# Moving expert-number columns, GpSimd clears, gated weights and the load of expert 3 around the start of a routed feed-forward block

## The edit

Expert numbers of the second wave (tiles 17 and up) are kept from column 24 on instead of 17 on. In the last two attention units (30 and 31) GpSimd does the clears ahead of the modulation of rows 26 and 27; the two `gate_weights` steps and `add_const(28)` stand behind the five first gathers. The token list's matmuls (`find_tokens`) and the step of ScalarE that feeds them stand one step earlier in unit 31. The last three transfers of expert 2's weights are issued at the start of unit 31, and the first two transfers of expert 3's weights wait until the first gather has landed.

```diff
+def column(j):
+    return j if j < WAVE_A else j - WAVE_A + 8 * ((WAVE_A + 7) // 8)
...
             for U in range(NU):
+                if U == NU - 1:
+                    home_free(AHEAD - 1)
+                    for n in range(1, CHUNKS):
+                        load_weights(AHEAD - 1, n, w_in[AHEAD - 1])
...
-                if U > FAST:
+                if FAST < U < NU - 1:
                     n = 3 * (U - FAST - 1)
...
                 if U == NU - 1:
-                    load_weights(AHEAD - 1, CHUNKS - 2, w_in[AHEAD - 1])
-                    load_weights(AHEAD - 1, CHUNKS - 1, w_in[AHEAD - 1])
...
                     sp.wait_ge(w_in[AHEAD - 1], 16 * CHUNKS)
                     sp.sem_inc(w_ready, 1)
+                    sp.wait_ge(slot_loaded[0], 16)
                     for g in range(AHEAD * CHUNKS, AHEAD * CHUNKS + 2):
                         load_on(g)
...
             clear_future(U, 1)
             row_power(26)
             row_hat(26)
+            clear_future(U, 2)
             low_piece(2 * U)
-            gate_weights(B - 1, 0)
+            clear_future(U, 3)
             row_modulate(26)
-            clear_future(U, 2)
             row_power(27)
-            clear_future(U, 3)
             row_hat(27)
 
             U = FAST + 4
             low_piece(2 * U - 1)
+            clear_future(U, 0)
             row_modulate(27)
-            clear_future(U, 0)
-            add_const(28)
             clear_future(U, 1)
             low_piece(2 * U)
-            gate_weights(B - 1, 1)
             clear_future(U, 2)
             clear_future(U, 3)
...
             for j in range(2, NB):
                 fetch(j)
-            for X in range(NT - QT + 1, NT):
+            gate_weights(B - 1, 0)
+            gate_weights(B - 1, 1)
+            for X in range(NT - QT, NT):
                 add_const(X)
...
                     if s == 4:
+                        if at == 4:
+                            find_tokens(1, ps_a, parts_a, EARLY, WAVE_A)
                         if at <= 2:
...
                         weigh(U, 1)
-                        if at == 4:
-                            find_tokens(1, ps_a, parts_a, EARLY, WAVE_A)
...
-                    tile_e[0:1, first:first + n], [mybir.EngineType.PE], min_val=0, max_val=E - 1,
+                    tile_e[0:1, column(first):column(first) + n], [mybir.EngineType.PE], min_val=0, max_val=E - 1,
...
+                    if s == 3 and at == 4:
+                        row_parts(1, parts_a, in_tile_a)
```

More of the change, by code:

```diff
@@ L220, in build @@
         turned = [v.rearrange("p (t k m) -> p t k m", t=2, k=KC) for v in (late_rows_f, parts_f[:, 0:2 * KC * P])]
-        expert_f = sb("expert_f", [P, NSLOT_T])
+        expert_f = sb("expert_f", [P, NSLOT_T + 8])
         token_f, empty = sb("token_f", [P, WAVE_B]), sb("empty", [P, WAVE_B])
@@ L224, in build @@
         token = sb("token", [P, NSLOT_T], I32)
-        tile_e = sb("tile_e", [P, NSLOT_T], I32)
-        need_e = sb("need_e", [P, NSLOT_T], I32)
+        tile_e = sb("tile_e", [P, NSLOT_T + 8], I32)
+        need_e = sb("need_e", [P, NSLOT_T + 8], I32)
         b1_t = sb("b1_t", [P, E + 1, F // P])
@@ L1609, in _ @@
                             keep_att((23, 24, 26)[at], ps_nd)
-                        if at == 4:
-                            row_parts(1, parts_a, in_tile_a)
                     if s == 5 and 1 <= at <= 2:
@@ L1638, in load_need @@
             def load_need(j):
-                return act.value_load(need_e[0:1, j:j + 1], min_val=1, max_val=E)
+                return act.value_load(need_e[0:1, column(j):column(j) + 1], min_val=1, max_val=E)
             def keep_att_pair(X, ps):
@@ L1970, in experts_of @@
                 link(tt(ecmp[:, 0:n, :], iota_s[:, 0:n, None].to_broadcast([P, n, E]), over_tiles(end, n), ALU.is_ge))
-                link(red(expert_f[:, lo:lo + n], ecmp[:, 0:n, :], AX.X, ALU.add))
-                link(ts(tile_e[:, lo:lo + n], expert_f[:, lo:lo + n], float(E - 1), None, ALU.min))
-                ts(need_e[:, lo:lo + n], expert_f[:, lo:lo + n], float(E - 1), 1.0, ALU.min, ALU.add).then_inc(found, 1)
+                at = slice(column(lo), column(lo) + n)
+                link(red(expert_f[:, at], ecmp[:, 0:n, :], AX.X, ALU.add))
+                link(ts(tile_e[:, at], expert_f[:, at], float(E - 1), None, ALU.min))
+                ts(need_e[:, at], expert_f[:, at], float(E - 1), 1.0, ALU.min, ALU.add).then_inc(found, 1)
             def early_step(U, s):
@@ L2146, in load_experts @@
                 _, values = nc.values_load_multi_w_load_instructions(
-                    tile_e[0:1, first:first + n], [mybir.EngineType.DVE], min_val=0, max_val=E - 1,
+                    tile_e[0:1, column(first):column(first) + n], [mybir.EngineType.DVE], min_val=0, max_val=E - 1,
                     skip_runtime_bounds_check_because="tile_e is a count of experts clamped to E - 1")
```

## The program it belongs to

```python
h = _layernorm(x) * (1 + ca) + sa
x = x + ga * attention(h, Wq, bq, Wk, bk, Wv, bv, Wo, bo, positions)   # causal, rope
h = _layernorm(x) * (1 + cb) + sb
route_prob = softmax(h @ switch_w + switch_b)
for e in range(8):
    y = gelu(h @ w1[e] + b1[e]) @ w2[e] + b2[e]
    out = where(argmax(route_prob) == e, y, out)
x = x + gb * out * max(route_prob)
```

## The kernel as it stood

| | |
|---|---|
| median time of 3 runs | 762.73 us (761.99 to 764.32) |
| profiled execution: time, span | 767.6 us, 765.1 us |
| TensorE matmul busy | 664.9 us (87%) |
| VectorE busy | 598.1 us (78%) |
| ScalarE busy | 514.6 us (67%) |
| GpSimd busy | 486.2 us (64%) |

### Its profile

One profiled execution on the slowest core, in us unless ns is written; L12 is line 12 of the kernel. 1 busy time (PEld: TensorE's weight loads), 2 busy tenths in 40 slices (PEclk: granted clock), 3 DMA queues, 4 the chain that ended last, 5 costly groups with the idle time before them and its releaser, 6 DMA issues.

```text
span 765.1 us, 21092 instructions
## 1 busy us (share of the span) xinstructions
PE 664.9 (87%) x7360; PEld 417.0 (55%) x7360; DVE 598.1 (78%) x1203; ACT 514.6 (67%) x1056; POOL 486.2 (64%) x639
## 2 busy tenths in 40 slices
PE   6866888998999999998998888569999999999993
PEld 5432444445555455554544544138777777778772
DVE  6657888898888988889888878816779867767764
ACT  2342989889899998999989987534655444444441
POOL 3531666788898888888888877850834433534431
PEclk8787999999999999999999999759999999999997
DMA  7101533324654444533634429897873322213100
GB/s 246 65 8 23 139 104 99 107 87 139 165 148 136 138 148 147 157 119 107 139 123 132 125 82 217 244 326 260 267 272 90 105 87 72 74 59 96 33 20 0
DMA packets 66835, 97.63 MB, mean 128 GB/s; under 512 B 12709, under 2 KB 46638, under 8 KB 66609
## 3 DMA queue, kind: packets, MB, share of 16 engines
q1 hardware_dynamic: 60128, 78.38, 34.3%
q0 software_dynamic: 4992, 16.85, 7.3%
q10 hardware_dynamic: 1616, 1.07, 0.4%
HBM read 69.56 MB, written 34.59 MB: 136 GB/s over the span
## 4 chain that ended last, share of the span: by engine, by line
PE 46%; DVE 33%; issue 8%; POOL 4%; ACT 3%; DMA 3%; SPq 1%; DVEq 0%; ACTq 0%; POOLq 0%
DVE homes L1837 10%; PE ps_max L1301 5%; PE ps_sc L1301 5%; PE ps_b L925 4%; PE ps_pv L1316 3%; PE ps_nd L1316 3%; PE ps_pv L1018 3%; PE ps_max L971 3%; DVE homes L1806 3%; DVE homes L1812 3%; DVE homes L1822 2%; PE ps_sc L1005 2%; PE ps_b L947 2%; PE ps_b L929 2%; PE ps_sc L988 2%
## 5 line engine op out<-in xcount | busy, mean ns | idle before, releaser
L1837 DVE TENSOR_REDUCE homes<-ps_max 128x2 f16<-128x768 f32 (+2 forms) x192 | 200.4, 1044 | 14.3 <-PE ps_max L978 14.1
L1489 ACT ACTIVATE shared<-ps_sc 128x1024 f32<-128x1024 f32 (+1 forms) x192 | 170.0, 885 | 37.9 <-PE ps_sc L1005 37.4
L754 POOL DMA_INDIRECT shared<-row_dram,token x39 | 52.8, 1354 | 118.6 <-DVE shared L2163 116.9
L627 POOL TENSOR_SCALAR_AFFINE_SELECT shared<-shared 128x512 f32<-128x512 f32 x128 | 84.9, 664 | 57.9 <-ACT shared L1489 57.7
L1018 PE MATMUL ps_pv<-shared,homes 128*32 128x512 f32 (+3 forms) x1024 | 92.2, 453 | 6.2 <-POOL shared L627 6.1
L675 POOL TENSOR_TENSOR homes<-homes 128x512 f16<-128x512 f32 x64 | 74.2, 1159 | 22.3 <-ACT homes L1503 22.3
L971 PE MATMUL ps_max<-homes 64*128 64x512 f16 (+3 forms) x512 | 69.2, 307 | 19.5 <-DVE homes L1837 18.3
L1301 PE MATMUL ps_max<-shared,homes 128*128 128x128 f16 x960 | 81.6, 223 | 2.7 <-DVE shared L2129 2.4
L1301 PEld LDWEIGHTS ps_max<-shared,homes 128*128 x960 | 68.5, 100 | 24.0 <-issue 4.9
L1301 PE MATMUL ps_sc<-shared,homes 128*128 128x128 f16 x912 | 76.3, 219 | 3.2 <-issue 3.2
L1634 ACT ACTIVATE shared<-ps_max,b_t 128x128 f32<-128x128 f32 x160 | 45.8, 370 | 48.0 <-PE ps_max L1301 45.0
(11 more groups left out here) (320 smaller groups left out, 1569.0 us busy)
## 6 DMA issues: line engine op xcount, KB each, us to landing
homes<-w SPq DMA_DIRECT2D x64, 256.0 KB, 3.1
w_dram<-homes SPq DMA_DIRECT2D x64, 256.0 KB, 3.3
homes<-w_dram SPq DMA_DIRECT2D x32, 512.0 KB, 6.5
row_dram<-rows SPq DMA_DIRECT2D x28, 256.0 KB, 3.5
row_dram<-mods_dram SPq DMA_DIRECT2D x32, 128.0 KB, 4.4
homes<-x SPq DMA_DIRECT2D x24, 128.0 KB, 3.4
homes<-mods_dram SPq DMA_DIRECT2D x12, 256.0 KB, 6.6
rows<-x SPq DMA_DIRECT2D x24, 128.0 KB, 4.3
```

Source lines behind the costliest of these rows:

```text
L627: nc.gpsimd.affine_select(out=diag, in_=diag, compare_op=ALU.is_ge, fill=0.0, base=0, pattern=[[0, HG], [1, P]], channel_multiplier=-1).th ...
L754: nc.gpsimd.indirect_dma_start(slots[:, j % NB, :], None, row_dram[0:known, :], of_slots(token, j), bounds_check=known - 1, oob_is_err=Fal ...
L1489: nc.scalar.activation(p_kb[:, :, first * L:(first + n) * L], ps_sc[:, :, 0:n * L], ACT.Exp, scale=SCALE).then_inc(exp_done, 1)
L1837: nc.vector.tensor_reduce(dst, ps_max[:, :, 0:n * L].rearrange("p j (m l) -> p j m l", m=n), AX.X, ALU.max).then_inc(max_done, 1)
```

## Expected

The prediction took the kernel at the seam to be bound by GpSimd's order, with TensorE waiting behind its clears. Its terms, 3.0 + 2.5 + 1.0 = 6.5 us, gave 756.2 us, range 752.2 to 760.8.

## On the chip

Change in run time: -1.0%.

The changed kernel took 756.6 us (median of 6 runs, 755.75 to 757.87) against 763.47 us for the kernel before beside it (6 runs, 761.99 to 765.54). The ratio is 0.9897 (95% interval 0.9874 to 0.9919): 7.9 us by the ratio, 6.9 us by the medians.

The account below looks back on a forecast made before the run.

Parts of the forecast that it names:

- GpSimd's order: At the seam, units 30 and 31: clears pass modulations, gated weights and a constant leave; scores 3 to 4 us earlier, counted 3.0 us.
- a shorter first gather: At the seam: without expert 3's transfers and with expert 2's mostly ended, 6.49 us falls to 4.0, a gain of 2.5 us.
- the columns of the expert numbers: Second wave, register loads at tiles 17, 25, 33: aligned reads save perhaps a third of a microsecond each, 1.0 us in all.
- held some back for VectorE: At the seam: not all of the 3 to 4 us reaches the gathers, as VectorE, making the token list, hardly moves.
- a GpSimd without a pause: Units 30 and 31: GpSimd works without a pause; gated weights and modulations push clears back 4.19 and 2.69 us.
- The clock, left out of the sum: TensorE's granted clock at the seam is 0.52, its lower level; if it rises earlier, the gain exceeds 6.5 us.
- The way to the other side: Expert 3's later load delays experts 3 to 7, colliding with late row stores and stalling tiles: about 766 us; slower 0.05.

## Review

### Why the time came out as forecast, and from other sources

The forecast was 756.2 us, a gain of 6.5 us; 756.6 us was measured, a gain of 6.9 us by the medians. That the sum fits so well is luck: two of its three terms were mis-sized, in opposite directions, and the errors nearly cancelled. It counted 5.5 us at the seam between attention and expert tiles, 3.0 us for GpSimd's order and 2.5 us for a shorter first gather, and 1.0 us from the columns of the expert numbers. The main cause is the columns: with them alone moved the kernel took 760.08 us against 765.74 us (ratio 0.9931, 5.3 us), and with them alone put back the changed kernel took 764.32 us (ratio 0.9985, 1.1 us left).

**The columns, counted at 1.0 us.** This is the step that failed most: "an aligned read should take perhaps a third of a microsecond off each", a size that no row of the trace gave. A load of eight expert numbers took 1944 to 2064 ns when it began at column 17, 18, 25 or 26 and 587 to 618 ns when it began at 8, 20, 24, 28 or 32. With the columns alone moved, the four loads of eight took 1.35 to 1.46 us less and the two of six 0.63 and 0.77 us less. The prediction also counted three loads and there are six: VectorE reads the same numbers, before the change at 634.3, 681.6 and 728.2 us. Its load delays the low half of a later tile's tokens, for which TensorE waits. At the step of about 5.5 us from tile to tile this wave has no slack for either: what the six loads took too long sums to 7.0 us, and the six tile steps shrank by 6.9 us in the trace with the columns alone. The Trainium skill (DMA: Bandwidth & Descriptors, section Latency and other measured facts) gives `tensor_load` a floor of about 600 ns. Eight registers from a multiple of four are at it, but a load of one register took 308 to 316 ns, below it; the measurement decides.

**GpSimd's order, counted at 3.0 us.** The mechanism was right: GpSimd's gated weights and modulations held up the clears, and the clears held up the first gather. The first clear of unit 31 came 3.6 us sooner and the first gather was issued 3.8 us sooner, so nothing of it was lost on the way, though the prediction held some back for VectorE. With GpSimd's order alone put back the gather was issued 2.8 us later again and the kernel took 761.03 us (ratio 0.9923; the changed kernel's was 0.9897). The prediction's picture of a GpSimd without a pause holds from 480 to about 499 us; ahead of the last two clears it waited 1.20 and 2.11 us for ScalarE.

What the seam is worth at the end is less sure. With the columns moved, 760.08 us fell to 756.11 us with all of the seam's changes but the wait on the first gather, 4.0 us; with the columns not moved, the seam brought 1.1 us, at most 2.8 by its interval. The traces explain much of the difference. The last clear that the change leaves in its place is the second of unit 30. From there to ScalarE's copy of tile 0, the first one gathered, took 30.9 us with the columns alone moved and 28.5 us with the seam's changes added, 31.2 us in the kernel before and 28.5 us with the seam alone changed: 2.4 and 2.8 us (28.4 to 29.7 us in all five traces with the seam changed). The rest of the 4.0 us lies ahead of the change. That clear came 1.8 us sooner in the one trace than in the other, and 1.4 us of this were there at 56 us already: TensorE's granted clock from 20 to 40 us was 0.96 against 0.85. So by these traces the seam brought 2.4 to 2.8 us, where 5.5 us were counted.

The gated weights were dear at their old place: the step took 1.70 us at 483.72 us, beside a VectorE that was busy for 8.76 us of the 9 from 478 to 487 us, and its second half 0.72 us at 498.22 us, where VectorE was idle; behind the gathers both together took 1.41 us. The Trainium skill (SBUF — State Buffer, section SBUF: two separate sides) says that a VectorE operation with two SBUF inputs and a GpSimd operation that reads SBUF shut each other out of a shared port; the rows agree in direction. Beside the slow step VectorE was comparing two tables in SBUF (from 483.14 us, two instructions, 3.36 us in all); that this comparison held the step isn't shown.

**The first gather, counted at 2.5 us.** This step failed outright. The gather was to fall from 6.49 to 4.0 us, "without expert 3's transfers beside it, and with expert 2's mostly ended"; it rose to 7.23 us. Over all traces it took 6.25 and 6.49 us in the two kernels with the transfers in their old order and 7.17 to 7.42 us in the six with the new one, also where GpSimd's old order was put back (7.42 us). Neither half of the reason held. Expert 3's transfers were not what the gather shared the DMA engines with: before the change they were issued at 508.64 us, 1.8 us before the gather landed, and in the changed kernel row stores kept the queue until after it had landed, so the added wait held nothing. Without that wait the kernel took 756.11 us, a ratio of 0.9878 where the changed kernel had 0.9897. Expert 2's last three transfers had not ended: before the change they landed at 504.3, 506.4 and 508.6 us, in the changed kernel at 501.4, 503.5 and 505.2 us, both times inside the gather (here from 500.20 to 507.43 us), and from 502 to 506 us the DMA engines were full (0.98 and 1.06). What makes the gather 0.8 us longer in the new order was not tried by itself.

**The clock, left out of the sum.** Both traces begin the expert tiles at TensorE's lower level (0.50, which is 1.2 GHz), after 5.7 us without a matmul before the change and 7.2 us in the changed kernel. Before the change the higher level is back at about 518 us (0.99 from 518 to 520), in the changed kernel's trace at about 512 us (0.96 from 512 to 514), and the step from tile 1 to tile 2 took 5.38 us against 6.74, most of the 1.8 us that the first wave is shorter in that trace. But with the wait on the first gather taken out that step took 6.75 us, and the kernel 756.11 us, no more than the 756.6 us with it, so it isn't a term to count on.

**The way to the other side**, a stall of tiles behind a late stream of weights, did not come: no step from tile to tile grew by more than 1.2 us in any trace (that to tile 7, up to 8.23 against 7.09 us), and half of that came back in the next step (6.30 against 6.93 us).

### What to carry to other kernels

When values are read into registers on an engine that has no slack, look at the register load as an instruction of its own: it isn't counted as busy and shows only as "issue" in front of the next instruction, on every engine that reads the table. Begin each such read at a multiple of four 32-bit words: eight took 0.6 us there and 1.9 to 2.1 us elsewhere. And before moving a transfer out of another's way, look in the queue's timeline whether the two overlap at all.

### What the runs showed of the hardware

- A register load's time on TensorE follows its start and its count: 310 to 316 ns for one register, 587 to 613 for eight from a multiple of four (columns 8, 20, 24, 28, 32), 827 to 832 for six from 36 or 40, 1944 to 1952 for eight from 17, 18, 25 or 26, 1463 to 1467 for six from 33 or 34. Eight are thus read faster than six. The very first load of the expert stage, eight from column 0, took longer on both engines (VectorE 842 to 860 ns, TensorE 870 to 1882); why is open.
- These numbers fit reads of four at a time where the start allows it and of one at a time elsewhere: one, two, three, eight and six reads, with some 230 to 300 ns for each read behind the first. That is worked out from them and not shown otherwise; a load of eight numbers in place of the last six was not tried.
